# A weight block held back to the first x tile, and another order of the first projection groups

## The chip, the cores and the metric

The kernel runs on all 8 cores of one Trainium2 chip. Cores 0 to 3 are one die, cores 4 to 7 the other. The time of a run is the device time of the slowest core in microseconds. Each core works alone on its own 1024 rows of the sequence; nothing is exchanged between cores.

## What is computed

One pre-norm layer on x of 8192 rows by 2048 columns:

```python
x = x + attn(_layernorm(x), Wqkv, q_norm_w, k_norm_w, Wo)   # qkv = h @ Wqkv; rmsnorm and rope on q, k
                                                            # causal, window 1024, 16 heads of 128
x = x + ffn(_layernorm(x), weight, rram_variation)          # ternary(x) @ (ternary(weight) + rram).T
```

For its 1024 rows a core also needs the 1024 rows before them (keys and values of the window), so it normalizes and projects 2048 rows: 16 tiles of 128 rows.

## The kernel before

Each engine has its own hand-written instruction list, and the lists meet only at semaphores. What matters here is the first 105 us, in which the first of V's four column blocks is made. Call x tile t x(t), with t from 0 to 15. For each t:

- SP loads x(t) (1 MB, lines 297, 299, 308) into one of four slots. x(0), the identity matrix (line 298), x(1) and the ones (line 300) are issued at once. Then line 302 makes SP wait for the third quarter of the first weight block, and only then the loop of line 303 goes on with x(2), x(3) and the rest; from x(4) on a slot is waited for as well.
- POOL issues the first weight block, `w_load(0)`, as its first act: four DMAs (line 405), the quarters w0 to w3, each read as f32 and written as bf16.
- DVE (loop at line 822) takes the statistics of x(t) (L827, L832), then copies the first half of the transposed tile t-1 out of PSUM (L835, semaphore `xt6_out`), then makes the two scalars of tile t (L841, L843).
- ACT (loop at line 726) takes the root for tile t (L729), then copies the second half of the transposed tile t-1 out (L733, `xt7_out`), then writes the normalized tile t (L739, `ln_out`), then moves V's group t-2 out of PSUM (L723). So in both lists the copy of tile t-1 stands behind the statistics of tile t.
- PE (`program`, line 506) transposes tile t with 16 small matmuls (L516), which below is T(t), and multiplies tile t by the block with 16 matmuls of 512 columns (L481, `v_group`), which is V(t). V(t) needs both copies of tile t. The order before is T(0), T(1), V(0), T(2), V(1), T(3), V(2) and so on to T(15), V(14), V(15). V(0) also waits for each weight quarter ahead of every fourth matmul.
- PE's list stands twice in the program, for a core without rows before it (core 0) and for all others; the branch is at line 704, behind a wait for the identity matrix and a load of `role`.

After V(15) PE goes on with the projections of Q and K, three more blocks of V, attention, the output projection and the second matrix product. SP's and POOL's later loads in these stages are released by counts of PE's groups or of ACT's tiles.

The two places on DVE and ACT that set the order around the change, neither touched by it:

```python
if t >= 1:                                  # DVE, after bn_stats and bn_aggr of tile t
    e.wait_ge(xt6_pe, t)
    e.tensor_copy(... 128 * (t - 1) ..., in_=bankb(6, 1024)).then_inc(xt6_out, 1)
...
e.wait_ge(ln_aggr, t + 1)                   # ACT: root of tile t
...
if 1 <= t <= NT:
    e.wait_ge(xt7_pe, t)
    e.copy(... 128 * (t - 1) ..., bankb(7, 1024)).then_inc(xt7_out, 1)
```

Of the kernel before, what the change touches and what calls it, by code (L numbers as in the profile page):

```python
# [15 lines left out]
NT = 16  # L16
# [14 lines left out]
VLAG = 1  # L31
# [30 lines left out]
def build_nc():  # L62
# [22 lines left out]
    def sb(name, shape, dtype):  # L85
        return nc.alloc_sbuf_tensor(name, shape, dtype).ap()
# [8 lines left out]
    ident = sb("ident", [128, 128], BF16)  # L95
# [14 lines left out]
    psb = ps.bitcast(BF16)  # L110
# [12 lines left out]
    def xln(t):  # L123
        return RB[:, 16384 + 2048 * (t % 2):16384 + 2048 * (t % 2 + 1)]

    def xlnT(d, tok, n):
        return RA[:, 2048 * d + tok:2048 * d + tok + n]

    def rows(region, width, off, stride, n, m):
        return bass.AP(region.tensor, off, [[width, 128], [stride, n], [1, m]])  # L130


    def bank(b):
        return ps[:, 512 * b:512 * (b + 1)]
# [4 lines left out]
    def vbank(g):  # L139

        return bank({END - 6: 5, END - 5: 6, END - 4: 5, END - 3: 6, END - 2: 7, END - 1: 7}.get(g, g % 3))

    def wslot(b):
        return RW[:, 8192 * (b % 2):8192 * (b % 2 + 1)]
# [4 lines left out]
    def qT(p, tok, n):  # L149
        return RC[:, 1024 * p + tok:1024 * p + tok + n]  # L150

    def vstg(n):
        return stg[:, 512 * (n % 4):512 * (n % 4 + 1)]
# [19 lines left out]
    def fw(k):  # L173
        if k < NFF_B // 2:
            return RB32[:, 12288 + 1024 * (k % 2):12288 + 1024 * (k % 2 + 1)]
        return RC32[:, 4096 + 1024 * (k % 2):4096 + 1024 * (k % 2 + 1)]

    def fr(k):
        if k < NFF_B // 2:
            return RB32[:, 14336 + 1024 * (k % 2):14336 + 1024 * (k % 2 + 1)]  # L180
        return RC32[:, 6144 + 1024 * (k % 2):6144 + 1024 * (k % 2 + 1)]
# [22 lines left out]
    def prob(n):  # L204
        if n % 4 == 2:
            return sqb[:, 0:1152]
        if n % 4 == 3:
            return stg[:, 2560:3712]
        return RW[:, 5888 + 1152 * (n % 4):5888 + 1152 * (n % 4 + 1)]
# [36 lines left out]
    def ffw(c, d):  # L246
        if c < 2:
            return RW[:, 8192 * c + 512 * d:8192 * c + 512 * (d + 1)]
        return RB[:, 8192 * (c - 2) + 512 * d:8192 * (c - 2) + 512 * (d + 1)]

    def sem(name):
        return nc.alloc_semaphore(name)

    c_in = [sem(f"c_in{i}") for i in range(5)]
    x_in = [sem(f"x_in{i}") for i in range(4)]
    ln_bn, ln_aggr, ln_std, ln_rcp, ln_rs, ln_out = (sem(n) for n in ("ln_bn", "ln_aggr", "ln_std", "ln_rcp", "ln_rs", "ln_out"))
    xt6_pe, xt7_pe, xt6_out, xt7_out = (sem(n) for n in ("xt6_pe", "xt7_pe", "xt6_out", "xt7_out"))
# [32 lines left out]
    with nc.Block() as block:  # L290
# [105 lines left out]
        @block.gpsimd  # L396
        def _(e):
            def w_load(b):
                c, g0, g1 = BLOCKS[b]
                if b >= 2:  # L400
                    e.wait_ge(pj_mm, BLOCKS[b - 2][2] + (6 if b == 9 else 0))
                for k in range(4):
                    if (6 <= b <= 8 and k) or b == 10:
                        e.wait_ge(pj_mm, BLOCKS[b - 2][2] + 3 * k + (2 if b == 10 else 0))
                    e.dma_start(out=wslot(b)[:, 2048 * k:2048 * (k + 1)],  # L405
                                in_=wqkv_d[c][:, 2048 * k:2048 * (k + 1)]).then_inc(w_in[b % 2][k], 16)

            w_load(0)
            for t in range(NT):
                if t == 10:  # L410
                    e.wait_ge(ln_out, 13)
                    w_load(1)
                e.wait_ge(pj_free, t + 1)
                e.dma_start(out=vhbm[0][:, 512 * t:512 * (t + 1)], in_=vstg(t)).then_inc(v0_spill[t % 4], 16)
            def ffl_load(k):
                c, i = divmod(k, 8)
                e.dma_start(out=fw(k), in_=wfT_d[c][:, 1024 * i:1024 * (i + 1)]).then_inc(fwl_in[k % 2], 16)
                e.dma_start(out=fr(k), in_=rrT_d[c][:, 1024 * i:1024 * (i + 1)]).then_inc(frl_in[k % 2], 16)

            def ffl_store(q):  # L420
                e.wait_ge(ff_out, 4 * q + 4)
                e.dma_start(out=ffhbm[q // 4][:, 2048 * (q % 4):2048 * (q % 4 + 1)],
                            in_=stg[:, 2048:4096]).then_inc(ffl_spill[q % 2], 16)

            for b in range(2, 11):
                w_load(b)

            e.wait_ge(tab, 12)
            ffl_load(28)
            ffl_load(29)  # L430
            w_load(11)
            e.wait_ge(ff_out, 58)
            ffl_load(30)
            ffl_store(14)
            ffl_load(31)
            ffl_store(15)
            def wo_load(c, k):
                e.dma_start(out=RB[:, WOB[c] + 2048 * k:WOB[c] + 2048 * (k + 1)],
                            in_=wo_d[c][:, 2048 * k:2048 * (k + 1)]).then_inc(wo_in[c], 16)


            for n in range(NSTEP):
                e.wait_ge(p_rcp, n + 1)
                e.tensor_scalar(out=prob(n), in0=prob(n), scalar1=rinv[:, n % 4:n % 4 + 1], scalar2=1.0, op0=ALU.mult,  # L444
                                op1=ALU.mult).then_inc(p_out, 1)
                if n >= 36 and n % 32 in (4, 8, 12, 16):
                    c = n // 32 - 1
                    e.wait_ge(s_mm, 32 * (c + 1))
                    wo_load(c, n % 32 // 4 - 1)
                if n in (106, 114, 122):  # L450
                    k = (n - 106) // 8
                    e.wait_ge(s_mm, 8 * (13 + k))
                    wo_load(3, k)
            e.wait_ge(s_mm, NSTEP)
            wo_load(3, 3)
# [3 lines left out]
        def _(e):  # L459
            e.wait_ge(c_in[1], 16)  # L460

            def w_wait(b, k):
                e.wait_ge(w_in[b % 2][k], 16 * (b // 2 + 1))

            def bank_free(g):
                if g >= 3:
                    e.wait_ge(pj_free, g - 2)

            def v_group(b, g, t):
                if g < END - 6:  # L470
                    bank_free(g)
                elif g == END - 6:
                    e.wait_ge(rms_std, 6)
                elif g in (END - 4, END - 3):
                    e.wait_ge(pj_free, g - 1)
                elif g == END - 1:
                    e.wait_ge(pj_free, g)
                for d in range(16):
                    if t == 0 and d % 4 == 0:
                        w_wait(b, d // 4)  # L480
                    m = e.matmul(vbank(g), xlnT(d, 128 * t, 128), wslot(b)[:, 512 * d:512 * (d + 1)],  # L481
                                 start=(d == 0), stop=(d == 15))
                m.then_inc(pj_mm, 1)
# [21 lines left out]

            def program(halo):

                for t in range(NT + VLAG):
                    if t < NT:
                        e.wait_ge(ln_out, t + 1)  # L510
                        for d in range(16):
                            if d == 0 and t >= 1:
                                e.wait_ge(xt6_out, t)
                            if d == 8 and t >= 1:
                                e.wait_ge(xt7_out, t)
                            m = e.transpose(psb[:, 6144 + 128 * d:6144 + 128 * (d + 1)], xln(t)[:, 128 * d:128 * (d + 1)], ident[:])  # L516
                            if d == 7:
                                m.then_inc(xt6_pe, 1)
                        m.then_inc(xt7_pe, 1)
                    if t >= VLAG:  # L520
                        e.wait_ge(xt6_out, t - VLAG + 1)
                        e.wait_ge(xt7_out, t - VLAG + 1)
                        v_group(0, t - VLAG, t - VLAG)
                for c in range(4):
                    for hh in range(4):
                        for g in range(2):
# [1 line left out]
                for c in range(4):  # L528
                    for hh in range(4):
                        for g in range(4):  # L530
                            n = K0 + 16 * c + 4 * hh + g
# [5 lines left out]
                for c in range(3):  # L537
                    for t in range(NT if c < 2 else NT - 4):
                        n = V1 + 16 * c + t
                        v_group(9 + c, n, t)  # L540
                        if n in (113, 114):
                            for g in (2 * (n - 113), 2 * (n - 113) + 1):
                                sum_rows(2 + g, k_hl[2 * g:2 * g + 2])
# [131 lines left out]
                for j in range(NQ):  # L675
# [4 lines left out]
                    for c in range(4):  # L680
                        n = 4 * j + c
# [6 lines left out]
                for c in range(4):  # L688
                    for j in range(NQ):
                        n = NQ * c + j  # L690
# [8 lines left out]
                        for d in range(16):  # L699
                            m = e.matmul(bank((n + 4) % 8), qT(d, 128 * j, 128), ffw(c, d), start=(d == 0), stop=(d == 15))  # L700
# [379 lines left out]
```

## Time and profile before

| | |
|---|---|
| time, median of 3 runs | 1082.98 us (1082.08 to 1083.3) |
| span of the profiled execution, slowest core (core 4) | 1080.4 us |
| spans of all cores | 1071.0 to 1080.4 us |
| PE busy on core 4 | 1013.9 us, 94% |
| DVE, ACT, POOL busy | 731.9, 438.0, 204.2 us |
| mean DMA rate | 135 GB/s |

The span runs from the first to the last instruction of the core; 2.6 us lie between it and the median time. All rows below are of core 4 unless their group says otherwise. In a row of the timeline the number in brackets is the idle time of the engine before it, and behind the arrow what ended it.

### The profile page before, as it was taken

Reading aid. Unit: us, or ns where it says so; the run is one execution under the profiler, and the core shown is the slowest. Engines: PE = TensorE matmul, PEld = TensorE weight load, DVE = VectorE, ACT = ScalarE, POOL = GpSimd, SP = SyncE. Lnnn points to the kernel's source line nnn. Section 1 sums busy time; section 2 is a strip of 40 time slices with the busy share of each in tenths; the row PEclk is TensorE's granted clock in tenths of the full one; section 3 lists DMA queues with packets and bytes.
Section 4 is the critical chain, followed back from the end, with each engine's and each line's share of the span. In section 5 each row is a group of like instructions: output and inputs, shape, how many; then the busy total and the mean of one; then the engine's idle time right before and its main releaser. Section 6 shows DMA issues by size and latency. Waiting matters only on the chain.

```text
span 1080.4 us, 19138 instructions; the slowest of 8 cores (1071.0 to 1080.4 us)
## 1 busy us (share of the span) xinstructions
PE 1013.9 (94%) x6284; PEld 536.5 (50%) x6284; DVE 731.9 (68%) x1222; ACT 438.0 (41%) x737; POOL 204.2 (19%) x222
## 2 busy tenths in 40 slices
PE   0899999999999999999999788888888999999998
PEld 0455444444444444444444376666667644444443
DVE  2783344488888764877688599999999576661221
ACT  1785333333333332311111499999999500000000
POOL 0012000000000000011000166766667400000000
PEclk9999999999999999999999899999999999999999
DMA  8986779854867859558400122554226282227222
GB/s 168 292 262 144 161 170 214 175 140 133 186 187 175 203 157 221 148 115 161 165 31 1 40 79 80 136 179 118 42 78 120 40 254 39 40 39 234 98 79 78
DMA packets 57380, 145.34 MB, mean 135 GB/s; under 512 B 21698, under 2 KB 25794, under 8 KB 53314
## 3 DMA queue, kind: packets, MB, share of 16 engines
q1 hardware_dynamic: 45858, 103.19, 30.9%
q0 software_dynamic: 11424, 40.90, 21.6%
q8 instruction: 55, 0.90, 0.3%
q14 instruction: 43, 0.35, 0.1%
HBM read 147.21 MB, written 26.21 MB: 161 GB/s over the span
## 4 chain that ended last, share of the span: by engine, by line
PE 67%; DVE 13%; DMA 7%; issue 6%; ACT 5%; DVEq 0%; POOL 0%; ACTq 0%; SPq 0%; POOLq 0%
PE ps L490 28%; PE ps L600 10%; PE ps L700 10%; PE ps L481 9%; DVE RW L967 5%; DMA RC<-rrT 3%; PE ps L561 3%; ACT sq L802 3%; PE ps L656 3%; PE ps L618 3%; DMA RW<-wqkv 2%; DVE RB L893 2%; DVE tmp L891 2%; DVE tmp L890 2%; DMA ffhbm<-stg 1%
## 5 line engine op out<-in xcount | busy, mean ns | idle before, releaser
L490 PE MATMUL ps<-RA,RW 128*128 128x512 bf16 x1536 | 332.2, 379 | 0.5 <-ACT sq L770 0.5
L490 PEld LDWEIGHTS ps<-RA,RW 128*128 128x128 bf16 x1536 | 150.2, 98 | 181.9 <-issue 1.0
L481 PE MATMUL ps<-RW,RA 128*128 128x512 bf16 x1024 | 228.8, 384 | 0.2 <-ACT RC L723 0.2
L967 DVE TENSOR_SCALAR_CACHE_REDUCE RW<-ps 128x1152 f32<-128x1152 f32 x128 | 173.0, 1352 | 15.5 <-PE ps L561 10.3
L481 PEld LDWEIGHTS ps<-RW,RA 128*128 128x128 bf16 x1024 | 100.6, 99 | 120.4 <-issue 6.2
L561 PE MATMUL ps<-RB,RC 128*128 128x512 bf16 (+1 forms) x384 | 90.8, 326 | 32.5 <-DVE RW L967 32.5
L911 DVE TENSOR_TENSOR ps<-ps,sq 128x512 f32<-128x512 f32 x90 | 62.6, 697 | 79.7 <-ACT sq L770 79.7
L600 PE MATMUL ps<-RB,RC 128*128 128x512 bf16 x512 | 111.2, 379 | 0.0
L767 ACT ACTIVATE RB<-ps,qkw_s 128x512 bf16<-128x512 f32 x64 | 44.0, 688 | 138.9 <-PE ps L490 136.0
L444 POOL TENSOR_SCALAR RW<-RW,rinv 128x1152 bf16<-128x1152 bf16 x64 | 78.1, 1229 | 107.2 <-DVE rinv L981 106.6
L405 POOL DMA_DIRECT2D RW<-wqkv x48 | 25.7, 546 | 371.8 <-PE ps L490 281.6
L802 ACT ACTIVATE RW<-RW,negm 128x1152 bf16<-128x1152 f32 x64 | 80.6, 1260 | 0.1
L600 PEld LDWEIGHTS ps<-RB,RC 128*128 128x128 bf16 x512 | 50.0, 98 | 59.6 <-issue 0.2
L1017 DVE SCALAR_TENSOR_TENSOR sq<-ps,RA 128x512 f32<-128x512 f32 x32 | 21.9, 691 | 82.8 <-PE ps L700 55.0
L723 ACT CAST stg<-ps 128x512 bf16<-128x512 f32 x48 | 28.1, 586 | 100.7 <-PE ps L481 100.7
L770 ACT ACTIVATE sq<-ps 128x512 f32<-128x512 f32 x96 | 56.6, 589 | 9.9 <-DVE ps L911 9.9
L561 PEld LDWEIGHTS ps<-RB,RC 128*128 128x128 bf16 x384 | 30.7, 97 | 59.3 <-issue 42.7
L564 PE MATMUL ps<-RW,ident 128*128 128x128 bf16 x256 | 56.2, 220 | 0.0
L700 PE MATMUL ps<-RB,RC 128*128 128x512 bf16 x256 | 55.4, 379 | 0.0
L700 PE MATMUL ps<-RW,RC 128*128 128x512 bf16 x256 | 55.4, 379 | 0.0
L827 DVE BATCH_NORM_STATS2 bnst<-RB 128x6 f32<-128x512 f32 x64 | 39.6, 681 | 23.0 <-DMA RB<-x_all 23.0
L767 ACT ACTIVATE RC<-ps,qkw_s 128x512 bf16<-128x512 f32 x32 | 22.0, 687 | 73.4 <-PE ps L490 73.4
(115 smaller groups left out, 1245.5 us busy)
## 6 DMA issues: line engine op xcount, KB each, us to landing
RW<-wqkv POOLq DMA_DIRECT2D x48, 512.0 KB, 11.3
RB<-x_all SPq DMA_DIRECT2D x16, 1024.0 KB, 7.5
RB<-wfT SPq DMA_DIRECT2D x22, 512.0 KB, 7.2
RB<-rrT SPq DMA_DIRECT2D x22, 512.0 KB, 9.2
RB<-wo POOLq DMA_DIRECT2D x16, 512.0 KB, 5.3
RA<-x_all SPq DMA_DIRECT2D x8, 1024.0 KB, 11.1
y<-sq SPq DMA_DIRECT2D x32, 256.0 KB, 3.0
ffhbm<-stg SPq DMA_DIRECT2D x14, 512.0 KB, 10.6
```

The source lines that it names most:

```text
L444: e.tensor_scalar(out=prob(n), in0=prob(n), scalar1=rinv[:, n % 4:n % 4 + 1], scalar2=1.0, op0=ALU.mult, op1=ALU.mult).then_inc(p_out, 1)
L481: m = e.matmul(vbank(g), xlnT(d, 128 * t, 128), wslot(b)[:, 512 * d:512 * (d + 1)], start=(d == 0), stop=(d == 15))
L490: m = e.matmul(bank(g % 3), wslot(b)[:, 512 * d + 128 * hh:512 * d + 128 * (hh + 1)], xlnT(d, tok, 512), start=(d == 0), stop=(d == 15))
L561: m = e.matmul(ps[:, base + 128 * cut:base + 128 * k1], q_ap(n), kT(HEADS[p], 128 * (j + cut), 128 * (k1 - cut)), start=cut == k0, stop=no ...
L564: m = e.matmul(ps[:, base + 128 * u:base + 128 * (u + 1)], ident[:], mask, start=False, stop=i == len(masked) - 1)
L600: m = e.matmul(bank(n % 4), qT(p, 128 * j, 128), RB[:, WOB[c] + 512 * h:WOB[c] + 512 * (h + 1)], start=(p == 0), stop=(p == NH - 1))
L700: m = e.matmul(bank((n + 4) % 8), qT(d, 128 * j, 128), ffw(c, d), start=(d == 0), stop=(d == 15))
L767: e.activation(out=dst, in_=bank(g % 3), func=AF.Identity, scale=wcol)
L770: e.activation(out=sqs(k), in_=bank(g % 3), func=AF.Square).then_inc(pj_free, 1)
L802: e.activation(out=prob(i), in_=sm(i), func=AF.Exp, scale=-1.0, bias=negm[:, i % 4:i % 4 + 1], accum_out=rowsum[:, i % 4:i % 4 + 1]).then_ ...
L911: e.tensor_add(acc, acc, sqs(k)).then_inc(rms_acc, 1)
L967: e.tensor_scalar(out=sm(i), in0=scores(i), scalar1=-1.0, scalar2=None, op0=ALU.mult, op1=ALU.min, accum_out=negm[:, i % 4:i % 4 + 1]).the ...
```

## The change

Three edits, all in the first 105 us. POOL waits for x(0) before it issues the first weight block. PE's order becomes T(0), T(1), V(0), V(1), T(2), V(2), T(3), V(3), T(4), T(5), V(4), T(6), V(5) and so on to T(15), V(14), V(15). And V(0) gets 18 more matmuls, six ahead of its matmuls 4, 8 and 12: the identity times four copies of itself, 512 columns wide, into PSUM bank 1, which nothing reads before V(1) overwrites it. The lists of SP, DVE and ACT are as before.

```diff
+            e.wait_ge(x_in[0], 16)
             w_load(0)
...
+            def warm(n):
+                for _ in range(n):
+                    e.matmul(bank(1), ident[:], rows(ident, 128, 0, 0, 4, 128), start=True, stop=True)
+
             def v_group(b, g, t):
...
                 for d in range(16):
+                    if g == 0 and d in (4, 8, 12):
+                        warm(6)
                     if t == 0 and d % 4 == 0:
                         w_wait(b, d // 4)
...
-                for t in range(NT + VLAG):
-                    if t < NT:
-                        e.wait_ge(ln_out, t + 1)
-                        ... (16 transposes)
-                    if t >= VLAG:
-                        e.wait_ge(xt6_out, t - VLAG + 1)
-                        e.wait_ge(xt7_out, t - VLAG + 1)
-                        v_group(0, t - VLAG, t - VLAG)
+                def x_transposes(t):
+                    e.wait_ge(ln_out, t + 1)
+                    ... (16 transposes)
+                def v0_group(t):
+                    e.wait_ge(xt6_out, t + 1)
+                    e.wait_ge(xt7_out, t + 1)
+                    v_group(0, t, t)
+
+                x_transposes(0)
+                x_transposes(1)
+                v0_group(0)
+                v0_group(1)
+                for t in (2, 3):
+                    x_transposes(t)
+                    v0_group(t)
+                x_transposes(4)
+                for t in range(5, NT):
+                    x_transposes(t)
+                    v0_group(t - 1)
+                v0_group(NT - 1)
```

## Rows read from the trace of the kernel before

**Rows 1.** Waits of PE over the whole span: total us, times, longest
```profile
PE ps L561 <- DVE RW L967: 32.5, 63, 5.1
PE ps L516 <- issue: 23.7, 2, 23.5
```

**Rows 2.** Timeline of PE, first 52 us: start, us, line, idle before
```profile
23.52 1.87 PE L516 MATMUL ps<-ident,RB 128*128 128x128 bf16 x16 [23.52 <-issue]
29.59 1.87 PE L516 MATMUL ps<-ident,RB 128*128 128x128 bf16 x16 [4.20 <-ACT RB L739]
31.25 5.72 PE L481 MATMUL ps<-RW,RA 128*128 128x512 bf16 x16
37.39 1.05 PE L516 MATMUL ps<-ident,RB 128*128 128x128 bf16 x16 [0.43 <-ACT RB L739]
38.28 3.62 PE L481 MATMUL ps<-RW,RA 128*128 128x512 bf16 x16
42.06 1.05 PE L516 MATMUL ps<-ident,RB 128*128 128x128 bf16 x16 [0.17 <-issue]
...
46.46 1.05 PE L516 MATMUL ps<-ident,RB 128*128 128x128 bf16 x16
...
50.87 1.05 PE L516 MATMUL ps<-ident,RB 128*128 128x128 bf16 x16
```

**Rows 3.** Timeline of DVE: statistics of x(0), x(2), x(3), a copy
```profile
12.52 2.47 DVE L827 BATCH_NORM_STATS2 bnst<-RB 128x6 f32<-128x512 f32 x4 [12.52 <-DMA RB<-x_all]
...
31.05 2.47 DVE L827 BATCH_NORM_STATS2 bnst<-RB 128x6 f32<-128x512 f32 x4 [4.03 <-DMA RB<-x_all]
...
33.87 0.63 DVE L835 COPY RA<-ps 128x1024 bf16<-128x1024 bf16 x1
...
35.50 2.47 DVE L827 BATCH_NORM_STATS2 bnst<-RB 128x6 f32<-128x512 f32 x4 [0.66 <-DMA RB<-x_all]
```

**Rows 4.** Timeline of ACT: tile 0, then tiles 2 and 4
```profile
17.57 2.09 ACT L739 ACTIVATE RB<-RB,nmr,rs 128x2048 bf16<-128x2048 f32 x1 [0.63 <-DVE nmr L843]
...
34.16 0.99 ACT L733 COPY RA<-ps 128x1024 bf16<-128x1024 bf16 x1
35.05 2.09 ACT L739 ACTIVATE RB<-RB,nmr,rs 128x2048 bf16<-128x2048 f32 x1
...
43.21 1.01 ACT L733 COPY RA<-ps 128x1024 bf16<-128x1024 bf16 x1 [0.49 <-PE ps L516]
44.12 2.10 ACT L739 ACTIVATE RB<-RB,nmr,rs 128x2048 bf16<-128x2048 f32 x1
```

**Rows 5.** SP's queue: its wait for weights, and its next issues
```profile
SPq L302 <- DMA RW<-wqkv: 18.6, 1, 18.6
...
23.11 0.97 SPq L308 DMA_DIRECT2D RB<-x_all  x2
```

**Rows 6.** Issue of x(0); time to landing of the x load issued at 46.3
```profile
L297 SPq DMA_DIRECT2D RB<-x_all x1: 362/362/362, 1.9 to 1.9; - x1
...
DMA to landing us min/median/max: 6.3/6.3/6.3
```

**Rows 7.** The identity load: issue and time to landing
```profile
L298 SPq DMA_DIRECT2D ident<-ident_c x1: 431/431/431, 2.3 to 2.3; - x1
...
DMA to landing us min/median/max: 13.8/13.8/13.8
```

**Rows 8.** Second weight block: POOL's four issues; landing of the third quarter
```profile
82.00 2.14 POOL L405 DMA_DIRECT2D RW<-wqkv  x4 [2.80 <-ACT RB L739]
...
DMA to landing us min/median/max: 13.3/13.3/13.3
```

**Rows 9.** The same third quarter's time to landing on core 7
```profile
DMA to landing us min/median/max: 11.6/11.6/11.6
```

**Rows 10.** First matmuls after an idle stretch before attention, cores 2 and 3
```profile
596.07 0.49 PE L561 MATMUL ps<-RB,RC 128*128 128x128 bf16 x3 [3.82 <-DVE RW L967]
...
599.09 0.80 PE L561 MATMUL ps<-RB,RC 128*128 128x128 bf16 x3 [4.22 <-DVE RW L967]
```

More of the change, by code:

```diff
@@ L506, in program @@
             def program(halo):
-                for t in range(NT + VLAG):
-                    if t < NT:
-                        e.wait_ge(ln_out, t + 1)
[L511 to L519, printed above, removed]
-                    if t >= VLAG:
-                        e.wait_ge(xt6_out, t - VLAG + 1)
-                        e.wait_ge(xt7_out, t - VLAG + 1)
-                        v_group(0, t - VLAG, t - VLAG)
+                def x_transposes(t):
+                    e.wait_ge(ln_out, t + 1)
+                    for d in range(16):
+                        if d == 0 and t >= 1:
+                            e.wait_ge(xt6_out, t)
+                        if d == 8 and t >= 1:
+                            e.wait_ge(xt7_out, t)
+                        m = e.transpose(psb[:, 6144 + 128 * d:6144 + 128 * (d + 1)], xln(t)[:, 128 * d:128 * (d + 1)], ident[:])
+                        if d == 7:
+                            m.then_inc(xt6_pe, 1)
+                    m.then_inc(xt7_pe, 1)
+                def v0_group(t):
[14 more added lines that the diff above has]
+                v0_group(NT - 1)
                 for c in range(4):
```

## Prediction

> **What bounds the kernel now.** I read PE's waits over the whole span first. PE loses 23.7 us before its first transposes and 32.5 us, in 63 pieces, in attention [rows 1]; elsewhere it is fed almost without a break. So whatever moves the moment at which PE falls into its steady pace moves the end by as much: everything later is released by PE's own groups. The question of this case is when that pace is reached, not when PE first works.
>
> PE's timeline shows where that is [rows 2]. T(0) at 23.52, T(1) at 29.59, V(0) at 31.25, then T(2) at 37.39, T(3) at 42.06, T(4) at 46.46, T(5) at 50.87. From T(3) on the step is 4.40 us. It holds on PE (16 transposes and 16 matmuls of a group) and on ACT at once: T(4) comes 0.24 us after the normalized tile that starts at 44.12 and takes 2.10, and that one stands behind a copy that starts 1.15 us after T(3)'s start [rows 4]. T(2), with 0.43 us idle before it, is held up by the normalized tile 2, which ends at 35.05 + 2.09 = 37.14 [rows 2, 4].
>
> Back from there: x(2) is there at 31.05 (DVE's wait ends on the DMA), its statistics take 2.47 us, then comes DVE's copy of tile 1 at 33.87, ACT's copy of tile 1 from 34.16 to 35.15, then the normalizing [rows 3, 4]. x(2) is issued at 23.11, when SP's 18.6 us wait for the third weight quarter ends, so it needs 7.9 us [rows 5]. The chain that sets the pace is thus third weight quarter, x(2), statistics, tile 2. Two fixed distances follow, with L the arrival of x(2): ACT's copy of tile 1 is complete at L + 4.1 (35.15 - 31.05), and T(5) starts at L + 19.8 (50.87 - 31.05).
>
> **The weight wait.** x(0) is issued at 1.9 and is there at 12.52 beside the weight quarters, 10.6 us [rows 3, 6]. A single x load later takes 6.3 us [rows 6]. Without weights beside it x(0) arrives at 1.9 + 6.3 = 8.2; between that and 12.5 I take 8.5. POOL then issues the four quarters. The nearest row for such a block with little beside it is the second one: its third quarter lands 13.3 us after its own issue, which is about 1.1 us after the first (a half of 2.14), so 14.4 us from the start; on core 7 it is 11.6 + 1.1 = 12.7 [rows 8, 9]. x(1) is still on its way for a while and shares the engines: it costs the block between nothing and half of a lone x load's time, 3 us; I take 0.9. The third quarter lands at 8.5 + 14.4 + 0.9 = 23.8 against 23.1 now; the bounds are 8.2 + 12.7 = 20.9 and 8.5 + 14.4 + 3 = 25.9. SP's x loads are queued behind this wait (x(2), then x(3), and everything after), and DVE, ACT and PE stand behind x(2). So L moves by +0.7 (from -2.2 to +2.8). The bytes are the same and the DMA engines were the limit of these 23 us: delaying one stream only reorders them, and the stream that SP waits for is the one put last.
>
> The trace says that a transfer issued by POOL slows one issued by SP: 10.6 against 6.3 us. The Trainium skill (DMA: Bandwidth & Descriptors, "Issuing engines are not separate DMA queues") says that DMAs of all issuing engines run on the same 16 engines and interleave. By that rule the x tiles gain only what the weights lose.
>
> **T(0), T(1), V(0) with its fill.** These come earlier. Tile 0 was normalized at 17.57 + 2.09 = 19.66, 7.1 us after x(0) arrived [rows 3, 4]; T(0) came only at 23.52, 7.4 us after the identity landed (2.3 + 13.8 = 16.1) [rows 2, 7]. What PE did in between the view calls "issue". The identity stands right behind x(0) in SP's queue; I put it at 9.0. Then T(0) is at 16.4, T(1) one round later, 1.9 + 0.1 + 1.0 + 2.1 + 0.3 = 5.4, so at 21.8, and V(0) at 23.5. V(0) now has 34 matmuls of 512 columns. At the higher clock 16 take 3.5 us, 0.216 each, and at the lower about twice that; V(0) took 5.72 now, so about 10 of its 16 ran at the lower level (16 x 0.216 = 3.5, and 2.2 us more) [rows 2]. The 34 take 7.3 us plus 1 to 2 us: V(0) ends near 32.5. The last quarter of the weights arrives some 2.5 us behind the third, at 26, before its turn. The 18 fill matmuls thus cost nothing, because:
>
> **V(1) ahead of T(2).** V(1) needs both copies of tile 1, and these stand behind the statistics of x(2) on DVE and ACT. They are complete at L + 4.1 = 35.9, with L = 31.75. So V(0)'s early end buys 3.4 us of idle time and nothing else. Cover: if V(0) ended later than 35.9, each us of it would count. Now V(1)'s 3.5 us (16 x 0.216) lie between that point and T(2), where they used to run behind T(2) and in ACT's shadow.
>
> **V(2) behind T(2), V(3) behind T(3).** A group right behind its own transposes waits for their copies: 1.15 us to the copy's start, 1.0 for it [rows 2, 4], 0.05 for the semaphore, 2.2 in all from T's start, of which 0.9 is T's own. Then 3.45 for the group. The step is 5.65 instead of 4.40, twice. That copy also needs x(3)'s statistics on both engines: x(3) was there by 35.5, 36.2 with the shift, so the root is possible at 39.2; T(2) ends at 40.4. Not binding by about 1 us.
>
> **T(5) right behind T(4).** ACT's list puts copy and normalizing between them: 1.15 + 0.9 + 2.1 + 0.25 = 4.40 with nothing for PE to do but 0.9 of T(4). V(3), which used to fill this, is already done. The step is unchanged in length, but a group is missing from it.
>
> **The sum.** T(5) starts at L + 4.1 + 0.05 + 3.45 + 5.65 + 5.65 + 4.40 = L + 23.3, before at L + 19.8. That is +3.5 us for the order, and +0.7 for L: +4.2. From T(5) on the order and the remaining work are the same as before, so the shift stays to the end; POOL's and SP's later loads are counted from the same groups and shift too. Span 1080.4 + 4.2 = 1084.6; with the 2.6 us that the median lies above the profiled span, 1087.2. Every core but those whose x(2) came early has this chain, the slowest among them.
>
> **Rivals.**
>
> *The clock falls in the new idle time.* V(0) ends 3.4 us before V(1) can start, on cores with a late x(2) 4 us or more, and T(4) and T(5) are 3.4 us apart. In the trace, 3.82 us idle on core 2 left the clock at its higher level (three matmuls in 0.49 us), 4.22 on core 3 did not (0.80) [rows 10]. One fall costs half of the time at the lower level; from V(0)'s case (2.2 us lost) 2.2 us. This gives 1089.4. For it speaks that the slowest of 8 cores counts; against it that the gaps are mostly under 3.82. The Trainium skill (TensorE: Matmul & The Clock Gate, "HAM oscillation — how this bites in real kernels") says that a wait between bursts of matmuls sends TensorE back to its lower clock, so the fill that warms V(0) can be undone before V(1). Chance 0.25.
>
> *T(0) does not come earlier.* If what PE did before T(0) doesn't start from the identity's landing, T(0) stays at 23.5, V(0) starts at 30.6 and ends at 39 to 40, 3 to 4 us past the gate. 1090.7. Chance 0.08.
>
> *The weights come sooner and the order's loss is mostly paid back.* At the lower bound L moves by -2.2, and the time is 1083.0 + 3.5 - 2.2 = 1084.3, within 0.2%. Cores with fast DMA speak for it, but the slowest core counts. Chance 0.12.
>
> *Faster.* x(2) is issued so early that the pace is reached sooner. The loss of 3.5 us in order is paid back from L - 3.5 on, and is over 0.2% better from L - 5.7. For that the third quarter would have to land at 17.4, 9 us after x(0), where the fastest row has 12.7. At L - 6 the time is 1080.5. Chance 0.05.
>
> **How the numbers follow.** The forecast, 1087.2, has 0.50. Its own bounds are L's upper end, 1083.0 + 3.5 + 2.8 = 1089.3, and about 1085.3 where L gains a little. The range takes in the clock's fall on top of L a little late, and most of the early case: 1084.2 to 1090.5, leaving out faster and the latest. A measurement of this kernel tells 0.2%, 2.2 us, from no change. Slower by more than that: 0.50 + 0.25 + 0.08 = 0.83. Within: 0.12. Faster: 0.05.
>
> **What would show it.** In the changed kernel's trace: DVE's wait for x(0) ends near 8.5 instead of 12.5, yet x(2)'s near 31.7. PE's T(0) is near 16.4 and V(0) ends by 33. V(1) starts 4.2 us after x(2) is there, with idle time before it. V(2) and V(3) have 1.3 us idle before them, T(5) about 3.4. T(5) is near 55. V(0)'s later matmuls, and V(1), at 0.216 us each show the clock; 0.43 in V(1) shows the rival. The prediction fails if x(2) arrives before 28, or if PE's waits from T(6) on are not as before.

## The result and the profile after

The changed kernel takes 1089.89 us (median of 17 runs) against 1082.65 us for the kernel before on the same chips; the ratio is 1.0058, 95% interval 1.0046 to 1.0069. That is slower, clear of noise, and 2.7 us above the forecast of 1087.2. The medians count every run; the ratio, like every mean over runs below, leaves out those in which the cores of a die ran at a lower granted clock throughout (two of the changed kernel's 17), and so is not their quotient. The spans of the profiled execution, from the view of all cores:

```profile
core 1: 1078.4 us, clock 0.996
...
core 3: 1088.2 us, clock 0.995
...
core 5: 1088.5 us, clock 0.992
...
core 7: 1077.8 us, clock 0.998
```

The slowest is core 5. Its PE timeline (start, us, line, idle before and what ended it); L522 are the transposes T, L488 the matmuls of V, L472 the fill. Beside it stand [rows 2]:

```profile
17.98 1.86 PE L522 MATMUL ps<-ident,RB 128*128 128x128 bf16 x16 [17.98 <-issue]
23.20 1.86 PE L522 MATMUL ps<-ident,RB 128*128 128x128 bf16 x16 [3.35 <-ACT RB L759]
24.86 1.84 PE L488 MATMUL ps<-RW,RA 128*128 128x512 bf16 x4
...
32.14 1.03 PE L488 MATMUL ps<-RW,RA 128*128 128x512 bf16 x4
37.06 5.12 PE L488 MATMUL ps<-RW,RA 128*128 128x512 bf16 x16 [3.90 <-ACT RA L753]
42.02 1.06 PE L522 MATMUL ps<-ident,RB 128*128 128x128 bf16 x16
44.32 3.61 PE L488 MATMUL ps<-RW,RA 128*128 128x512 bf16 x16 [1.25 <-ACT RA L753]
47.77 1.06 PE L522 MATMUL ps<-ident,RB 128*128 128x128 bf16 x16
50.18 3.61 PE L488 MATMUL ps<-RW,RA 128*128 128x512 bf16 x16 [1.35 <-ACT RA L753]
53.63 1.06 PE L522 MATMUL ps<-ident,RB 128*128 128x128 bf16 x16
58.04 1.86 PE L522 MATMUL ps<-ident,RB 128*128 128x128 bf16 x16 [3.35 <-ACT RB L759]
```

The first lines are the early start: T(0) at 17.98, V(0) from 24.86, its last matmuls at 32.14 (the dots stand for V(0)'s other matmuls and the fill between them). Then nothing for 3.90 us, until ACT's copy of tile 1 releases V(1) at 37.06. V(2) and V(3) each wait for the copy behind their own transposes (1.25, 1.35), and T(5) waits 3.35 us for its normalized tile. Two lines have a duration that doesn't fit: V(1) takes 5.12 us where V(2) takes 3.61, and T(5) 1.86 where T(4) takes 1.06.

The releasers of that chain on core 5, from the timelines of POOL, SP and DVE (they answer to [rows 3, 5]):

```profile
9.32 2.28 POOL L405 DMA_DIRECT2D RW<-wqkv  x4 [8.62 <-DMA RB<-x_all]
...
25.26 1.39 SPq L308 DMA_DIRECT2D RB<-x_all  x2
...
8.81 2.47 DVE L847 BATCH_NORM_STATS2 bnst<-RB 128x6 f32<-128x512 f32 x4 [8.81 <-DMA RB<-x_all]
...
32.81 2.47 DVE L847 BATCH_NORM_STATS2 bnst<-RB 128x6 f32<-128x512 f32 x4 [12.69 <-DMA RB<-x_all]
```

x(0) is there at 8.81 instead of 12.52 and the weights are issued behind it; but x(2), which SP issues on the third weight quarter, is there at 32.81. V(1) starts 4.25 us after that.

The durations that don't fit are the granted clock of TensorE, which has two levels, 1.2 and 2.4 GHz. The windows view of core 5 shows it as a share of the higher one (window, length, busy time and count of PE, PEld, DVE, ACT, POOL, then granted clock, DMA share, GB/s):

```profile
34.00:44.00 10.00, 6.01 (x32) 2.86 (x32) 6.17 (x16) 4.61 (x6) 0.55 (x1) 0.83 0.87 304
44.00:54.00 10.00, 8.32 (x55) 4.42 (x56) 6.05 (x13) 6.53 (x8) 1.09 (x2) 1.00 0.51 156
54.00:66.00 12.00, 8.65 (x58) 5.00 (x56) 7.20 (x16) 7.08 (x7) 0.54 (x1) 0.72 0.66 229
```

0.83 and 0.72 are stretches in part at 1.2 GHz and in part at 2.4. In the kernel before, the granted clock is 1.00 on all eight cores from 34 to 66 us; core 4:

```profile
34.00:66.00 32.00, 31.41 (x224) 16.71 (x222) 26.07 (x60) 26.76 (x30) 3.82 (x7) 1.00 0.87 281
```

**Where the 7 us are.** Four marks were read from each core's timeline: the start of DVE's statistics of x(2), the start of T(5), the start of the first group of the projection of Q (Q), and the end. Means over the eight cores of the profiled execution, in us; the rows below "changed" are the experiments of the next section:

| kernel | x(2) | T(5) | T(5) minus x(2) | T(5) to Q | Q to the end | ratio to before (95%) |
|---|---|---|---|---|---|---|
| before | 30.53 | 50.19 | 19.65 | 51.87 | 974.7 | |
| changed | 30.62 | 55.27 | 24.66 | 53.75 | 974.6 | 1.0058 (1.0046 to 1.0069) |
| wait alone | 30.39 | 51.99 | 21.60 | 51.93 | 975.3 | 1.0003 (0.9991 to 1.0015) |
| order alone | 30.48 | 55.12 | 24.64 | 52.39 | 975.8 | 1.0058 (1.0036 to 1.0079) |
| changed, no fill | 30.40 | 56.35 | 25.95 | 53.47 | 973.6 | 1.0075 (1.0052 to 1.0099) |
| changed, idle time filled | 30.65 | 54.95 | 24.30 | 51.84 | 975.0 | 1.0049 (1.0026 to 1.0072) |
| changed, behind once | 31.15 | 54.60 | 23.44 | 51.84 | 974.8 | 1.0025 (1.0010 to 1.0039) |
| x ungated (SP's wait for the weights left out), wait | 19.86 | 54.88 | | 51.86 | 978.3 | 1.0054 (1.0032 to 1.0075) |
| gate on the first quarter, wait | 29.69 | 51.42 | 21.73 | 51.97 | 976.5 | 1.0010 (0.9992 to 1.0029) |
| x ungated, wait, fill | 19.34 | 54.52 | | 51.84 | 975.5 | 1.0046 (1.0021 to 1.0071) |
| x ungated alone | 29.84 | 49.79 | 19.95 | 51.90 | 979.1 | 1.0001 (0.9987 to 1.0016) |
| wait and fill | 30.68 | 52.11 | 21.43 | 51.84 | 976.1 | 1.0012 (1.0003 to 1.0021) |
| x(2) earlier, wait, fill | 29.86 | 50.97 | 21.11 | 51.84 | 975.4 | 1.0009 (0.9997 to 1.0020) |

Before and changed differ at Q by 109.03 - 102.06 = 7.0 us and behind Q by nothing (974.7 and 974.6): in these two executions the shift goes through to the end undiminished. It splits like this. x(2) comes 0.1 later. On the four cores where V(1) ran at the higher clock, T(5) is at x(2) + 23.7, 4.1 more than before: the order. On the other four it is 25.2 to 26.4, which is 0.9 on the mean: the clock in V(1). T(5) to Q takes 53.3 to 54.7 on all eight instead of 51.9, 1.9 on the mean: the clock behind T(4). 0.1 + 4.1 + 0.9 + 1.9 = 7.0.

The 7.0 is read from one execution of each kernel. The timed ratio gives 5.0 to 7.5 us, so it lies inside, near the upper end. The profiled execution of the kernel before was a quick one: its mean core span is 1076.8 us, where that of the 15 runs beside e1 to e4 is 1078.1; the changed kernel's is 1083.7 in the profile and 1083.6 over 15 runs. Whether a part of the shift is as a rule won back behind Q stays open.

### The profile page after: what moved, and what is told of

It reads as the page before. It is cut to its first block, busy times and chain, and to the rows that moved or that the text cites. A ratio compares the mean times of both kernels' runs of the same rounds, so it can differ in the third digit from the quotient of the medians.

```text
span 1088.5 us, 19175 instructions; the slowest of 8 cores (1077.8 to 1088.5 us)
## 1 busy us (share of the span) xinstructions
PE 1020.6 (94%) x6302; PEld 540.0 (50%) x6302; DVE 732.1 (67%) x1222; ACT 438.1 (40%) x737; POOL 203.7 (19%) x222
## 4 chain that ended last, share of the span: by engine, by line
PE 70%; DVE 12%; issue 6%; ACT 5%; DMA 5%; DVEq 0%; POOL 0%; ACTq 0%; SPq 0%; POOLq 0%
PE ps L497 30%; PE ps L620 10%; PE ps L720 10%; PE ps L488 10%; DVE RW L987 5%; PE ps L581 3%; ACT sq L822 3%; PE ps L676 2%; PE ps L638 2%; DVE RB L913 2%; DVE tmp L911 2%; DVE tmp L910 2%; DMA ffhbm<-stg 1%; DMA RW<-wqkv 1%; DMA RB<-x_all 1%
## 5 line engine op out<-in xcount | busy, mean ns | idle before, releaser
L488 PE MATMUL ps<-RW,RA 128*128 128x512 bf16 x1024 | 231.5, 387 | 6.7 <-ACT RA L753 6.5
L488 PEld LDWEIGHTS ps<-RW,RA 128*128 128x128 bf16 x1024 | 101.0, 100 | 129.1 <-issue 15.9
L581 PE MATMUL ps<-RB,RC 128*128 128x512 bf16 (+1 forms) x384 | 90.8, 326 | 32.1 <-DVE RW L987 32.1
```

The source lines that it names most:

```text
L581: m = e.matmul(ps[:, base + 128 * cut:base + 128 * k1], q_ap(n), kT(HEADS[p], 128 * (j + cut), 128 * (k1 - cut)), start=cut == k0, stop=no ...
```

## The experiments

**Each edit alone.**

```diff
 # e1: the wait alone (against before)
+            e.wait_ge(x_in[0], 16)
             w_load(0)
```

> Only the first edit: POOL's weight block waits for x(0); PE's order is that of before, no fill. My theory (the order costs about 4 us, the clock about 3, the wait nothing): x(0) is there near 8.4 and T(0) starts near 18, but x(2) comes within 1 us of before's 28 to 32, so T(2) starts at x(2) + 6.4 and T(5) at x(2) + 19.8. Time within 1.5 us of before (ratio 0.9985 to 1.0015). Rival (the wait itself pushes x(2) back and is the loss): x(2) 2 us or more later than before on the slowest cores and a ratio of 1.002 or more. Rival (the early start is a gain that the order then throws away): ratio under 0.998.

Measured: 1.0003 (0.9991 to 1.0015), and x(2) at 30.39. The wait doesn't push x(2) back. But T(5) is at x(2) + 21.6, not + 19.8. The PE timeline of its slowest core (L482 are V's matmuls, L517 the transposes) shows why:

```profile
25.86 4.51 PE L482 MATMUL ps<-RW,RA 128*128 128x512 bf16 x16
38.02 1.86 PE L517 MATMUL ps<-ident,RB 128*128 128x128 bf16 x16 [7.64 <-ACT RB L740]
39.67 4.43 PE L482 MATMUL ps<-RW,RA 128*128 128x512 bf16 x16
```

V(0) is done early, PE stands still for 7.64 us, and T(2) and V(1) run at the lower clock and end late (1.86 and 4.43 us, where [rows 2] have 1.05 and 3.62). T(2) itself still starts 6.4 us after x(2). So working earlier on what doesn't set the pace has a price of its own, about 1.9 us at T(5) here. By the slowest core's time it is not told from no change; the mean of the eight core spans is 1079.3 us over its 8 runs, against 1078.1 over the 15 of the kernel before.

```diff
 # e2: the order alone = the changed kernel without e.wait_ge(x_in[0], 16) and without warm(6)
```

> Only the second edit: PE's new order; the weights are not held back, no fill. My theory: T(0), T(1) and V(0) come as late as before and V(0) ends near 37, past the copies of tile 1 at x(2) + 4.2, so V(1) is behind V(0) without idle time and T(5) starts near 37 + 3.5 + 5.8 + 5.8 + 4.4 = 56.5, 5.6 us later than before. The clock falls behind T(4) as in the changed kernel and costs 1.9 us more up to the first group of Q, but not ahead of V(1). In all +7.5 us, ratio 1.007, a little worse than the changed kernel. Rival (the loss is in the wait or the fill): ratio under 1.003.

Measured: 1.0058, the whole loss of the changed kernel. T(5) is at 55.1, not 56.5, and in only two of eight cores did the clock fall behind T(4), so its ratio is a little lower than the 1.007 expected, though the interval holds both. Its slowest core (L485 V, L519 T):

```profile
30.75 8.94 PE L485 MATMUL ps<-RW,RA 128*128 128x512 bf16 x32
39.53 1.06 PE L519 MATMUL ps<-ident,RB 128*128 128x128 bf16 x16
41.84 3.61 PE L485 MATMUL ps<-RW,RA 128*128 128x512 bf16 x16 [1.25 <-ACT RA L750]
...
55.55 1.86 PE L519 MATMUL ps<-ident,RB 128*128 128x128 bf16 x16 [3.35 <-ACT RB L756]
```

V(0) and V(1) run as one block of 32 without a gap, and the waits of 1.25 and 3.35 us are those of the changed kernel, to the hundredth. They belong to the order. That the whole loss is as large as the changed kernel's is chance: here V(1) ran at the higher clock on all eight cores but started late on most, because V(0) ended past the copies of tile 1 (T(5) at x(2) + 23.7 on two cores, up to + 26.6 on this one), where the changed kernel has V(0) early and the clock down.

**The fill.**

```diff
 # e3: the changed kernel without the fill
-                    if g == 0 and d in (4, 8, 12):
-                        warm(6)
```

> The changed kernel without its 18 fill matmuls. My theory: V(0) is cheaper but not on the path; it ends when the last weight quarter lets it, near 29 to 30, so PE is idle for 5 to 6 us ahead of V(1) and the clock is at its lower level in V(1) on all cores instead of four of eight: T(5) at x(2) + 25.5 on nearly all cores. 0.5 to 1.5 us slower than the changed kernel, ratio to before 1.006 to 1.0075. Rival (the fill is on the path): 1 us or more faster than the changed kernel, ratio under 1.005.

Measured: 1.0075 (1.0052 to 1.0099) and T(5) at x(2) + 25.9. V(1) is slow on all eight cores now; on the slowest:

```profile
36.61 6.35 PE L486 MATMUL ps<-RW,RA 128*128 128x512 bf16 x16 [5.85 <-ACT RA L751]
```

5.85 us idle ahead of it and 6.35 us for a group that takes 3.6. So the 18 fill matmuls are not on the path; they shorten the idle time and are worth 1.3 us at T(5) (25.95 - 24.66) in the profiled executions. The two timed ratios overlap.

```diff
 # e4: the changed kernel with more fill where PE waits
                 v0_group(0)
+                warm(4)
+                e.wait_ge(ln_bn, 9)          # first statistics of x(2)
+                warm(8)
                 v0_group(1)
...
                 x_transposes(4)
+                e.wait_ge(pj_free, 2)
+                warm(12)
```

> The changed kernel with more fill, in the idle time ahead of V(1) (four, and eight more once x(2)'s first statistics are done) and of T(5) (twelve). Nothing else is moved. My theory (the loss is about 4 us of order and 3 us of the clock): V(1)'s matmuls all 0.216 us apart, T(5) at x(2) + 23.8 on all cores, and 51.9 us from T(5) to the first group of Q as before, where the changed kernel needs 53.3 to 54.7. 2.8 us faster than the changed kernel, ratio to before 1.0035 to 1.0045. Rival (the clock isn't what costs; the whole 7 us is order): the same time as the changed kernel, 1.0058.

The second wait is for ACT to have moved V(1) out of the bank that the fill writes.

Measured: 1.0049 (1.0026 to 1.0072). T(5) to Q is 51.84 us on the mean, as before, with the order unchanged: the 1.9 us behind T(4) were the clock. From 34 to 66 us the granted clock is 1.00 on all eight cores; core 6 of this run, and core 5 of the changed kernel:

```profile
34.00:66.00 32.00, 28.55 (x190) 14.93 (x188) 21.54 (x49) 21.52 (x23) 2.72 (x5) 1.00 0.72 244
34.00:66.00 32.00, 22.99 (x141) 12.29 (x142) 19.43 (x44) 18.22 (x20) 2.18 (x4) 0.84 0.68 230
```

On core 2 (L472 fill):

```profile
36.01 3.62 PE L488 MATMUL ps<-RW,RA 128*128 128x512 bf16 x15 [1.52 <-ACT RA L758]
...
51.97 2.75 PE L472 MATMUL ps<-ident 128*128 128x512 bf16 x12
55.49 1.05 PE L522 MATMUL ps<-ident,RB 128*128 128x128 bf16 x16 [0.76 <-ACT RB L764]
```

Ahead of V(1) it held the clock on all eight cores, V(1) takes 3.62 us on each, and on four of them T(5) is at x(2) + 23.7. On the others it came at a price. On the slowest one V(0) ended late and the fill itself stood in V(1)'s way:

```profile
35.11 2.75 PE L472 MATMUL ps<-ident 128*128 128x512 bf16 x12
37.70 3.62 PE L488 MATMUL ps<-RW,RA 128*128 128x512 bf16 x16
```

x(2) was there at 31.49 on that core, so V(1) could have started at 35.7; it started at 37.70. Two cores lose some 2 us by this and two more up to 0.5, and so the mean of T(5) minus x(2) is 24.3 instead of 23.7. What is left, 4 us, is order.

The time of the slowest core can't decide between theory and rival: the interval holds the 1.0045 of the one and the 1.0058 of the other. The means of the eight core spans are sharper. Over the runs of the same session they are 1082.3 us here (8 runs), 1084.8 without any fill (e3, 4 runs) and 1078.1 in the kernel before (15 runs). So fill that does no work wins 2.5 us over e3 with the order the same, and 4.3 us stay.

**The order's price by the step.**

```diff
 # e5: the changed kernel, one tile of lag again from T(3) on
-                for t in (2, 3):
-                    x_transposes(t)
-                    v0_group(t)
-                x_transposes(4)
-                for t in range(5, NT):
+                x_transposes(2)
+                for t in range(3, NT):
                     x_transposes(t)
                     v0_group(t - 1)
```

> The changed kernel, but PE's order goes back to one tile of lag at once: T(0), T(1), V(0), V(1), T(2), T(3), V(2), T(4), V(3) and so on. V(2) and V(3) no longer stand right behind their own transposes. My theory (each step's price can be read off: 5.75 us where a group stands right behind its transposes, 4.40 otherwise, the lone pair of transposes is left over): T(5) at x(2) + 4.25 + 3.46 + 3 x 4.40 = x(2) + 20.9 plus what the clock costs after the two idle stretches (0 to 3 us), so x(2) + 22 to 24, about 2 us before the changed kernel's 24.7 on average. Ratio to before 1.003 to 1.005. Rival (any order with V(1) ahead of T(2) costs the same): T(5) at x(2) + 24.7 and 1.0058.

Measured: 1.0025 (1.0010 to 1.0039), T(5) at x(2) + 22.6 to 24.6. Two groups less behind their own transposes, and over half of the timed loss is gone (0.25% instead of 0.58%). In the profiled executions it is 3.1 of the 7.0 us: 1.2 between x(2) and T(5), and the 1.9 behind T(5), where the clock held (51.84). On the slowest core, T(2) is at 41.31 and T(3) at 45.71, the expected 4.40, with the clock falling in both idle stretches:

```profile
36.55 4.92 PE L488 MATMUL ps<-RW,RA 128*128 128x512 bf16 x16 [4.81 <-ACT RA L750]
41.31 1.06 PE L522 MATMUL ps<-ident,RB 128*128 128x128 bf16 x16
45.71 1.58 PE L522 MATMUL ps<-ident,RB 128*128 128x128 bf16 x16 [3.35 <-ACT RB L756]
47.51 4.37 PE L488 MATMUL ps<-RW,RA 128*128 128x512 bf16 x15 [0.22 <-issue]
```

Expected without the clock was + 20.9; the best core has 22.6, so it fell on every core here, and cost 1.6 us at least. The mean is + 23.4, 2.5 us behind that sum: up to T(5) the order should have won 2.8 us (23.7 - 20.9), and by this estimate the clock took most of it back.

**What would make x(2) earlier.**

```diff
 # e6: before, with the wait, and SP's gate left out
-            e.wait_ge(w_in[0][2], 16)
...
+            e.wait_ge(x_in[0], 16)
             w_load(0)
```

> The weight wait of the change, PE's order of before, no fill, and SP's wait for the third weight quarter left out, so that x(2) and x(3) are issued right behind x(1). My theory (x(2) sets the pace): x(2) is there near 19 instead of 30.5, the weights' last quarter near 29 to 30, V(0) ends near 31 to 33, T(2) follows at once, near 32, and T(5) is near 45 to 47 against 50.2. 3 to 5 us faster than before, ratio 0.995 to 0.997; what the clock loses while V(0) waits for weights is in the width. Rival (the DMA engines bound it, the weights now come as much later as x(2) comes sooner): T(5) near 50 and a ratio of 0.999 to 1.001.

Measured: 1.0054, slower, where I had expected 0.995 to 0.997. x(2) came 11 us sooner (19.86, behind DVE's other work), and T(5) 4.7 us later. PE's timeline of the slowest core:

```profile
24.37 3.87 PE L481 MATMUL ps<-RW,RA 128*128 128x512 bf16 x8
32.59 1.86 PE L481 MATMUL ps<-RW,RA 128*128 128x512 bf16 x4 [4.35 <-DMA RW<-wqkv]
39.06 1.86 PE L481 MATMUL ps<-RW,RA 128*128 128x512 bf16 x4 [4.61 <-DMA RW<-wqkv]
```

V(0) now waits for weights, twice, and ends after 40. The weights' last quarter lands at 38.7 on the mean, where it landed at 25.4 in the kernel before and near 26 in e1. I had counted x(2) and x(3) as its only rivals; with x(0) and x(1) normalized early, x(4) and x(5) are released too (issued at 16.2 and 22.7 on the mean, against 25.8 and 26.7 in e1) and run beside it. My theory that x(2) alone sets the pace fell here: weights and x tiles together do.

```diff
 # e7: as e6, but SP waits for w_in[0][0] in place of w_in[0][2]
```

> As the kernel without SP's wait, but SP waits for the first weight quarter instead of none. x(2) is issued near 16 and is there near 23, the last weight quarter near 29. My theory: V(0)'s end, not x(2), sets T(2), as without the wait; the same time within 1 us of that kernel, 0.995 to 0.998 of before. Rival (x(2) is still what sets the pace): T(2) at x(2) + 6.4 on all cores, near 29.5, and the faster of the two.

Measured: 1.0010 (0.9992 to 1.0029). x(2), issued some 6 us sooner than in e1, is there 0.7 us sooner (29.69), and the last quarter lands at 32.3. Not the same as e6, as I had it, and no gain.

```diff
 # e9: as e6, with the fill in V(0)
```

> As the kernel without SP's wait, with the 18 fill matmuls of the change in V(0). My theory (the wait for weights inside V(0) lets the clock fall, the fill holds it up): V(0) ends within 1.5 us of the last weight quarter's landing, V(1) at 0.216 us a matmul on all cores, 1 to 2 us faster than without fill, ratio to before 0.994 to 0.996. Rival (the fill is late work, queued ahead of the last quarter's matmuls): 1 us or more slower than without fill.

Measured: 1.0046 (1.0021 to 1.0071), and T(5) at 54.5 against e6's 54.9. Neither theory: no gain and no loss from the fill is seen beside e6, where the last quarter comes as late (38.4).

```diff
 # e8: before, with e.wait_ge(w_in[0][2], 16) left out and nothing else
```

> The kernel before with SP's wait for the third weight quarter left out and nothing else: the weights start at once, as before, and x(2) and x(3) follow x(1) without a pause. My theory (the first 30 us are bound by the DMA engines; only the pause of some 2 us between x(1) and x(2) is to be had): x(2) is there near 28 instead of 30.5, the weights still before V(0) needs them, V(0)'s end near 36 sets T(2), T(5) near 49.2 instead of 50.2. About 1 us faster, ratio 0.998 to 1.000. Rival (x tiles that flow freely push the weights back, as in the kernel with both edits): the last weight quarter after 34, V(0) waits for it, ratio over 1.002.

Measured: 1.0001 (0.9987 to 1.0016). The early part went as expected: T(5) at 49.8, 0.4 us sooner. But Q to the end took 979.1 us in this execution against 974.7. The waits of PE on its slowest core show where (total, times, longest; to be read beside [rows 1]):

```profile
PE ps L560 <- DVE RW L966: 35.9, 62, 9.2
...
PE ps L489 <- ACT sq L769: 2.6, 1, 2.6
```

The wait for DVE ahead of attention (at 607 us) is 9.2 us instead of 5.1, and there is a wait of 2.6 us at 434 us. Why DVE is later there, over 500 us behind the edit, stays open. It is hardly the edit's doing: this execution, 1088.6 us, is one of the two longest of the 10 that count here, whose mean core span is 1079.1 us against 1078.7 in 23 runs of the kernel before, and that kernel has a single run as long (1089.3, beside e5).

```diff
 # e10: before, with the wait and the fill; order of before
```

> The change without its order: POOL's weights wait for x(0), V(0) has its 18 fill matmuls, PE's order is that of before. My theory (with the order of before there is no loss of order; the idle time moves ahead of T(2), is 4 to 6 us long, and the clock falls there whatever stood ahead of it): T(2) at x(2) + 6.4, T(5) at x(2) + 21 to 21.6, as with the wait alone (21.6), 51.9 us from T(5) to the first group of Q. Ratio 0.9995 to 1.0015. Rival (the fill is what the early start needs, and with it the clock holds): T(5) at x(2) + 19.7 and 1.5 to 2 us faster than the wait alone.

Measured: 1.0012 (1.0003 to 1.0021), T(5) at x(2) + 21.4: the first theory. With 4.13 us idle ahead of T(2) on the slowest core the fill bought nothing (L488 V, L523 T):

```profile
37.85 1.67 PE L523 MATMUL ps<-ident,RB 128*128 128x128 bf16 x16 [4.13 <-ACT RB L746]
39.32 4.70 PE L488 MATMUL ps<-RW,RA 128*128 128x512 bf16 x16
```

```diff
 # e11: as e10, SP's gate in two
-            e.wait_ge(w_in[0][2], 16)
+            e.wait_ge(w_in[0][1], 16)
             for t in range(2, NT):
...
+                if t == 3:
+                    e.wait_ge(w_in[0][3], 16)
```

> As the kernel with wait and fill in the order of before, but SP issues x(2) on the second weight quarter and x(3) on the fourth, instead of both on the third. An attempt to beat the kernel before. My theory: x(2) is there near 27.5, the last quarter near 28, V(0) ends near 32.5 and T(2) starts near 34, with too little idle time for the clock to fall; then x(3), near 34.5, holds up T(3) to 41. T(5) near 49.7, ratio 0.9985 to 1.0005: what is won at x(2) is given back at x(3), since the DMA engines have the same bytes to move. Rival (x(2) alone sets the pace): T(5) at x(2) + 19.7, near 47.5, ratio under 0.998.

Measured: 1.0009 (0.9997 to 1.0020). x(2) is 0.8 us sooner than in e10, not 3; x(3) is later. DVE on the slowest core waits for x(3) again:

```profile
36.58 2.47 DVE L836 BATCH_NORM_STATS2 bnst<-RB 128x6 f32<-128x512 f32 x4 [2.11 <-DMA RB<-x_all]
```

Five ways of ordering the loads (e1, e6, e7, e8, e11), and none is faster than the kernel before. No run shows what filling PE's wait ahead of attention would give, where the clock falls in the kernel before too (below).

## Why the prediction was right, and what was mis-sized

**What sets the pace.** Right. V(1) starts 4.25 us after x(2) (4.15 forecast), V(0) ends at 32.1 on the mean (32.5), and its early end is not seen in the end. T(0) is at 16.3 on the mean (16.4), but that fit is luck. The forecast put it 7.4 us behind the landing of the identity. On six cores it starts at 15.2 to 15.9, and what it waits for there is the normalized tile 0; on the other two, cores 3 and 5, it is at 19.0 and 18.0, and the view calls the time ahead of it "issue" again. As PE then stands still ahead of V(1) on every core, this costs nothing.

**x(2).** Forecast + 0.7, measured + 0.1 on the mean. The third weight quarter did land later, by about the 0.7 forecast, at 23.4 against 22.8; x(2) then needed less time. "Delaying one stream only reorders them" held in e1 as well (30.39).

**The order.** Forecast x(2) + 23.3, measured + 23.7 on the four cores without a fall ahead of T(5). The steps of 5.65 are 5.75 and 5.86 (42.02, 47.77, 53.63), the last one 4.41 (to 58.04), with 4.40 forecast. The term is 4.1 us instead of 3.5 (23.7 less 19.65, the mean of the kernel before, where the forecast took core 4's 19.8); e2 shows that it belongs to the order alone. This miss of + 0.6 and that of - 0.6 at x(2) cancel by luck.

**No change of slope later.** Right in the profiled executions: Q to the end is the same (974.7 and 974.6).

**The clock.** This is what the sum lacks: it had + 4.2 us, the profiles show + 7.0, and 2.8 of that are the clock, which the sum put at nothing. The mechanism was named, as a rival with a chance of 0.25 and one fall at 2.2 us; its 1089.4 is close to what came, and the range holds the result because it was drawn wide enough for this rival. It happened on four cores in V(1) and on all eight behind T(4). The step that failed is a reading of [rows 10]: "3.82 us idle on core 2 left the clock at its higher level". It didn't. The matmuls right behind the wait are fast, but the group after them on the same core, which I did not look at, is this one:

```profile
596.72 5.30 PE L481 MATMUL ps<-RW,RA 128*128 128x512 bf16 x16
```

5.30 us instead of 3.62: the clock fell about when the work came back, not in the idle time. The windows view of that core has it at 1.00 over the wait and at 0.64 behind it:

```profile
592.00:596.00 4.00, 0.26 (x2) 0.00 (x0) 3.68 (x6) 0.00 (x0) 0.00 (x0) 1.00 0.03 10
596.00:600.00 4.00, 3.93 (x15) 1.71 (x16) 2.60 (x3) 3.99 (x5) 0.00 (x0) 0.64 0.70 252
```

The same is seen on core 3 of the changed kernel, where T(5) is fast and V(4) is not:

```profile
55.35 1.05 PE L522 MATMUL ps<-ident,RB 128*128 128x128 bf16 x16 [3.35 <-ACT RB L759]
56.24 5.30 PE L488 MATMUL ps<-RW,RA 128*128 128x512 bf16 x16
```

So "the gaps are mostly under 3.82" was no argument against the rival. The Trainium skill (TensorE: Matmul & The Clock Gate, "HAM oscillation — how this bites in real kernels") says that a wait between bursts of matmuls sends TensorE back to its lower clock. That held against my row behind T(4) on eight of eight cores of the changed kernel, and with the same 3.35 us in e2 on two of eight. That the clock is the cause and not a neighbour of it is shown by e4, which holds it up by work alone and gets the 1.9 us back in the profile, with the order's 4 us left standing.

**In e6 my theory of the loads was too simple.** It took the stream that waits last as the only one that counts. The third weight quarter was a gate for SP, and by the times of issue and landing it also kept x(4) and x(5) off the engines while the weights came; no run takes these two loads away alone.

## What to carry to other kernels

Work moved ahead of a wait on another engine's loop gains nothing if that loop waits for something else, here the next tile; find the last wait, then see what the moved work used to hide. A group placed right behind its own transposes pays the round trip over the engines that copy them; one tile of lag hides it. And when an idle stretch is judged, read the clock and the durations of the whole group of work behind it, not of the first instruction.

## What was not expected of the hardware

- The clock can fall after work has come back: 3.35 us idle ahead of T(5), T(5) in 1.05 us, then V(4) in 5.30. In the changed kernel T(5) to Q lost 1.4 us or more on eight of eight cores, with the same idle time in e2 on two of eight. What tells these apart stays open.
- It fell on one core of the changed kernel after an idle stretch of only 2.62 us, and stayed up on another with 3.17.
- x(0), a load of 1 MB with no weights beside it and only x(1) and small loads of SP's own behind it, arrived at 8.3 us on the mean from an issue at 1.9, as against 12.1 with the weights beside it; but issuing x(2) 6 us sooner (e7 beside e1) brought it only 0.7 us sooner.
- A single execution can lose some us far behind an edit that isn't to blame: one of e8 waits 9.2 us ahead of attention, the kernel before 5.1, while the mean core spans over all their runs lie within 0.5 us of each other. No cause was found.
